# Layer 3's mixture of experts: weights moving past four stationary pooled vectors, four experts in column groups, both image pairs' tokens kept

## The edit

Both pairs' normed tokens are kept (`XN` gets a second half). TensorE's order becomes norm and logits of the first pair, norm and logits of the second, pooling of the first, pooling of the second; VectorE's passes over the first pair's logits stand between the groups of the second pair's norm, and the exponentials of a pair stand inside ScalarE's work for the norm and for the pooling.

The experts run four at a time. In the first product the pooled vectors of an expert, padded to 32 columns, are stationary, and its 128x512 weights move; the four experts write four bands of 32 partitions of one PSUM bank. ScalarE copies the bank out, four 128x128 transposes bring the hidden values back onto the partitions, VectorE adds the bias and ScalarE applies gelu. The second product has the hidden values stationary (32 columns) and 128x128 pieces of the weights moving, again in four bands. The slots of weights are five, each for four experts, and lie in the two halves of `XN` and in `LG`; each is filled once what lay there has been read. The results leave PSUM with one copy per group; 16 small DMAs bring the rows into the order of the output phase, and the second bias is added there.

```diff
@@ -61,7 +61,7 @@
...
     ("ident", P), ("ones", P), ("center", P), ("eps", 1),
-    ("gate", 2 * P), ("gate_b", 1), ("b1", NEXP3 * 4), ("b2", NEXP3),
+    ("gate", 2 * P), ("gate_b", 1), ("b1", NEXP3 * 4), ("b2", P),
 ]
...
@@ -2177,32 +2177,32 @@
...
         QH = HID // P
-        EG = 2
-        XN = sb("XN", [P, 2 * TOK])
+        EG, PADDED = 4, 32
+        NG = NEXP3 // EG
+        NT = TOK // P
+        XN = sb("XN", [P, 2, 2 * TOK])
         SQ = sb("SQ", [P, 4, CH])
         RST = sb("RST", [P, 4, CH])
         PM = sb("PM", [P, 2, TOK])
         LG = sb("LG", [P, TOK])
-        V4 = sb("V4", [P, 4])
+        V4 = sb("V4", [P, 8])
         M8 = sb("M8", [P, 8])
         XT = sb("XT", [P, 2, 3 * P])
-        PO = sb("PO", [P, NB, NEXP3])
-        WR = sb("WR", [P, 2 * 2 * EG * HID])
-        SLOTS, SLOT = 4, 2 * EG * HID
-        def slot(u, part):
-            buf = WR if u < 2 else LG
-            at = u % 2 * SLOT + part * EG * HID
-            return buf[:, at:at + EG * HID]
-        W1 = [slot(u, 0).rearrange("p (e h) -> p e h", e=EG) for u in range(SLOTS)]
-        W2 = [slot(u, 1).rearrange("p (e q m) -> p e q m", e=EG, q=QH) for u in range(SLOTS)]
-        HS = sb("HS", [P, 2, EG, QH, NB])
-        OT = sb("OT", [P, NB, NEXP3])
-        OE = sb("OE", [P, NB, P])
+        PO = sb("PO", [P, NEXP3, PADDED])
+        HT = SQ[:, 0:2, :]
+        HS = SQ[:, 2:4, :].rearrange("p u (e q b) -> p u e q b", e=EG, q=QH)
+        OT = RST[:, :, :].rearrange("p a n -> p (a n)").rearrange("p (n o) -> p n o", o=P)
+        OE = XT[:, :, :].rearrange("p a n -> p (a n)")[:, 0:NB * P].rearrange("p (b o) -> p b o", b=NB)
         PS = ctx.enter_context(nc.psum_tensor("l3f_PS", [P, 8, CH], F32))
+        HALFW = EG * HID
+        SLOT = [XN[:, 0, 0:TOK], XN[:, 0, TOK:], LG[:, :], XN[:, 1, 0:TOK], XN[:, 1, TOK:]]
+        SLOTS = len(SLOT)
+        W1 = [t[:, 0:HALFW].rearrange("p (e h) -> p e h", e=EG) for t in SLOT]
+        W2 = [t[:, HALFW:2 * HALFW].rearrange("p (e q m) -> p e q m", e=EG, q=QH) for t in SLOT]
         loaded = sem("loaded")
         l_mm, l_out, l_max, p_exp, p_rec, p_up = (sem(n) for n in ("l_mm", "l_out", "l_max", "p_exp", "p_rec", "p_up"))
...
+        def gather(engine, g, b):
+            first = (b % 2) * HALF + g
+            engine.dma_start(OE[first:(b % 2 + 1) * HALF:EG, b, :], OT[PADDED * g + b:PADDED * g + b + 1, :, :]
+                             ).then_inc(oe_in, 16)
         block = ctx.enter_context(nc.Block())
         @block.sync
         def _(sp):
             sp.dma_start(W[:, :], pack).then_inc(loaded, 16)
-            for u in range(SLOTS):
-                if u == 2:
+            for n in range(NG):
+                u = n % SLOTS
+                if n == 0:
+                    sp.wait_ge(po_mm, NT)
+                if n == 2:
                     sp.wait_ge(chosen, 2)
-                sp.dma_start(W1[u], w1[:, u * EG:(u + 1) * EG, :]).then_inc(w1_in[u], 16)
-                sp.dma_start(W2[u], w2[:, u * EG:(u + 1) * EG, :, :]).then_inc(w2_in[u], 16)
-            with sp.Fori(1, NG // SLOTS) as gg:
-                for u in range(SLOTS):
-                    at = (gg * SLOTS + u) * EG
-                    sp.wait_ge(h_mm, (gg - 1) * SLOTS + u + 1)
-                    sp.dma_start(W1[u], w1[:, bass.ds(at, EG), :]).then_inc(w1_in[u], 16)
-                    sp.wait_ge(o_mm, (gg - 1) * SLOTS + u + 1)
-                    sp.dma_start(W2[u], w2[:, bass.ds(at, EG), :, :]).then_inc(w2_in[u], 16)
+                if n == 3:
+                    sp.wait_ge(po_mm, 2 * NT)
+                if n >= SLOTS:
+                    sp.wait_ge(h_mm, n - SLOTS + 1)
+                sp.dma_start(W1[u], w1[:, n * EG:(n + 1) * EG, :]).then_inc(w1_in[u], 16)
+                if n >= SLOTS:
+                    sp.wait_ge(o_mm, n - SLOTS + 1)
+                sp.dma_start(W2[u], w2[:, n * EG:(n + 1) * EG, :, :]).then_inc(w2_in[u], 16)
+            sp.wait_ge(oe_zero, 1)
+            sp.wait_ge(o_up, NG)
+            for b in range(NB // 2):
+                for g in range(EG):
+                    gather(sp, g, b)
             for n in range(2 * NB):
                 sp.wait_ge(y_up, (n + 1) * NCH // 2 + 4)
                 at = n * TOK // 2
...
@@ -2270,9 +2284,11 @@
                     ins.then_inc(po_mm, 1)
                 pe.wait_ge(chosen, pr + 1)
+                if pr:
+                    pe.wait_ge(po_up, 1)
                 for t in range(NT):
...
@@ -2280,42 +2296,54 @@
                         pooled(t - 1)
                 pooled(NT - 1)
...
-            pe.wait_ge(po_up, 4)
-            with pe.Fori(0, NG // SLOTS) as gg:
-                def hidden(u):
-                    n = gg * SLOTS + u
-                    pe.wait_ge(w1_in[u], (gg + 1) * 16)
-                    pe.wait_ge(h_b, n + 1)
-                    for e in range(EG):
-                        for q in range(QH):
-                            at = (e * QH + q) * NB
-                            ins = nc.tensor.matmul(PS[:, u % 2, at:at + NB], W1[u][:, e, q * P:(q + 1) * P],
-                                                   PO[:, :, bass.ds(n * EG + e, 1)].rearrange("p b e -> p (b e)"),
-                                                   start=True, stop=True)
-                    ins.then_inc(h_mm, 1)
-                def second(u):
-                    n = gg * SLOTS + u
-                    pe.wait_ge(w2_in[u], (gg + 1) * 16)
-                    pe.wait_ge(h_up, n + 1)
-                    pe.wait_ge(o_up, n + 1)
-                    for e in range(EG):
-                        for q in range(QH):
-                            ins = nc.tensor.matmul(PS[:, 2 + u % 2, e * NB:(e + 1) * NB], W2[u][:, e, q, :],
-                                                   HS[:, u % 2, e, q, :], start=(q == 0), stop=(q == QH - 1))
-                    ins.then_inc(o_mm, 1)
-                hidden(0)
-                for u in range(1, SLOTS):
-                    hidden(u)
-                    second(u - 1)
-                second(SLOTS - 1)
-            pe.wait_ge(o_up, NG + 2)
-            for pr in range(2):
-                nc.tensor.transpose(PS[:, 4 + pr, 0:P], OT[:, 2 * pr:2 * pr + 2, :].rearrange("p b e -> p (b e)"),
-                                    w("ident")).then_inc(oe_mm, 1)
+            normed(0)
+            logits(0)
+            pe.wait_ge(l_out, NCH + 4)
+            normed(1)
+            logits(1)
+            pooling(0)
+            pooling(1)
+            def hidden(n):
+                pe.wait_ge(w1_in[n % SLOTS], (n // SLOTS + 1) * 16)
+                if n >= 2:
+                    pe.wait_ge(h_out, n - 1)
+                for g in range(EG):
+                    ins = nc.tensor.matmul(PS[PADDED * g:PADDED * (g + 1), n % 2, :], PO[:, n * EG + g, :],
+                                           W1[n % SLOTS][:, g, :], start=True, stop=True)
+                ins.then_inc(h_mm, 1)
+            def columns(n):
+                pe.wait_ge(h_out, n + 1)
+                if n >= 2:
+                    pe.wait_ge(h_b, n - 1)
+                for q in range(QH):
+                    ins = nc.tensor.transpose(PS[:, 2 + n % 2, q * P:(q + 1) * P], HT[:, n % 2, q * P:(q + 1) * P],
+                                              w("ident"))
+                ins.then_inc(ht_mm, 1)
+            def second(n):
+                pe.wait_ge(w2_in[n % SLOTS], (n // SLOTS + 1) * 16)
+                pe.wait_ge(h_up, n + 1)
+                if n >= 2:
+                    pe.wait_ge(o_up, n - 1)
+                for q in range(QH):
+                    for g in range(EG):
+                        ins = nc.tensor.matmul(PS[PADDED * g:PADDED * (g + 1), 4 + n % 2, 0:P], HS[:, n % 2, g, q, :],
+                                               W2[n % SLOTS][:, g, q, :], start=(q == 0), stop=(q == QH - 1))
+                ins.then_inc(o_mm, 1)
+            pe.wait_ge(po_up, 2)
+            hidden(0)
+            for n in range(NG):
+                if n + 1 < NG:
+                    hidden(n + 1)
+                columns(n)
+                if n >= 1:
+                    second(n - 1)
+            second(NG - 1)
             pe.wait_ge(oe_up, NB)
             for n in range(NB * NCH):
                 b, j = divmod(n, NCH)
...
-                        act.wait_ge(po_mm, pr * NT + t - 1)
-                    nc.scalar.copy(XT[:, t % 2, :], PS[:, 4 + t % 2, 0:3 * P]).then_inc(t_out, 1)
+                nc.scalar.activation(PM[:, pr, :], LG[:, :], ACT.Exp, bias=V4[:, 4 * pr:4 * pr + 1],
+                                     accum_out=V4[:, 4 * pr + 1:4 * pr + 2]).then_inc(p_exp, 1)
+            def take_turned(pr, t):
+                act.wait_ge(t_mm, pr * NT + t + 1)
+                if pr or t >= 2:
+                    act.wait_ge(po_mm, pr * NT + t - 1)
+                nc.scalar.copy(XT[:, t % 2, :], PS[:, 4 + t % 2, 0:3 * P]).then_inc(t_out, 1)
+            for g in range(4):
...
+            take_logits(0)
+            for g in range(4):
```

(180 more changed lines are left out.)

## The computation

```python
def _L3_ffn_ref(x, gate_w, gate_b, weight1, weight2):
    B, S, D, E, H, O, K = (512, 2048, 128, 64, 512, 128, 8)
    Bn, Sn, Dn = x.shape
    logits = jnp.einsum('bsd,ed->bse', x, gate_w) + gate_b
    probs = jax.nn.softmax(logits, axis=1)
    vals, idx = jax.lax.top_k(probs.transpose(0, 2, 1), K)
    topv = vals.transpose(0, 2, 1)
    topi = idx.transpose(0, 2, 1)
    flat_idx = topi.reshape(Bn, K * E)
    gathered = jnp.take_along_axis(x, flat_idx[:, :, None], axis=1)
    gathered = gathered.reshape(Bn, K, E, Dn)
    pooled = jnp.einsum('bked,bke->bed', gathered, topv)
    ones = jnp.ones((E, Bn, 1), dtype=x.dtype)
    h = jnp.concatenate([pooled.transpose(1, 0, 2), ones], axis=-1)
    h = jax.nn.gelu(jnp.einsum('ebd,edh->ebh', h, weight1), approximate=False)
    h = jnp.concatenate([h, ones], axis=-1)
    out = jnp.einsum('ebh,eho->ebo', h, weight2)
    out = out.transpose(1, 0, 2)
    weighted = jnp.einsum('beo,bke->bkeo', out, topv).reshape(Bn, K * E, O)
    outputs = jnp.zeros((Bn, Sn, O), dtype=x.dtype)
    outputs = outputs.at[jnp.arange(Bn)[:, None], flat_idx].add(weighted)
    return outputs

t = t + _L3_ffn_ref(_ln_t(t), ...)   # _ln_t: layer norm over the channels
```

## Baseline

| | |
|---|---|
| time before, median of 3 runs | 7036.9 us (7023.29 to 7044.16) |
| the profiled execution's own time | 7022.78 us |
| its span | 7021.0 us |
| mean granted clock of TensorE | 0.847 |
| busy: TensorE matmuls, its weight loads | 73%, 31% of the span |
| busy: VectorE, ScalarE, GpSimd | 75%, 51%, 58% of the span |
| `layer3_ffn` | from about 6555 us to the end |

### Profiler output for the unedited kernel

One profiled execution on the slowest core, in us unless ns is written; L12 is line 12 of the kernel. 1 busy time (PEld: TensorE's weight loads), 2 busy tenths in 40 slices (PEclk: granted clock), 3 DMA queues, 4 the chain that ended last, 5 costly groups with the idle time before them and its releaser, 6 DMA issues. The chain is left out here.

```text
span 7021.0 us, 68695 instructions
## 1 busy us (share of the span) xinstructions
PE 5096.6 (73%) x17990; PEld 2144.5 (31%) x17990; DVE 5256.4 (75%) x4668; ACT 3585.2 (51%) x6117; POOL 4055.2 (58%) x2153
## 2 busy tenths in 40 slices
PE   6666656666666666666666657787789899899789
PEld 2221112221112221112221113344444433444468
DVE  7999987999988999978999975555556522799421
ACT  5666656666656666656665654435521165322430
POOL 5889955989855988856988942010045500567200
PEclk8887878888878888878988778888889999999875
DMA  5777755777755777745777741000000000000024
GB/s 156 183 177 178 179 137 147 178 175 183 182 134 144 179 179 182 183 132 141 184 180 182 183 119 45 0 6 1 0 7 0 10 0 0 1 0 0 15 79 148
DMA packets 222662, 756.69 MB, mean 108 GB/s; under 512 B 32896, under 2 KB 33024, under 8 KB 219264
## 3 DMA queue, kind: packets, MB, share of 16 engines
q1 hardware_dynamic: 222336, 753.09, 41.8%
HBM read 633.42 MB, written 67.11 MB: 100 GB/s over the span
## 5 line engine op out<-in xcount | busy, mean ns | idle before, releaser
L931 POOL TENSOR_TENSOR l_R<-l_R 128x1024 f32<-128x1024 f32 x1024 | 2392.5, 2357 | 333.5 <-DMA l_R<-l_du 296.6
L1041 DVE TENSOR_TENSOR_SCAN l_PS<-l_PS,l_HL,l_R 128x1024 f32<-128x1024 f32 x896 | 2107.4, 2352 | 189.4 <-ACT l_PS L747 116.7
L396 PE MATMUL l_PS<-l_S,l_SEL 96*128 96x512 bf16 x2048 | 754.0, 457 | 1381.0 <-ACT l_HL L760 1247.7
L747 ACT ACTIVATE l_PS<-l_PS,l_A 128x512 f32<-128x512 f32 x2048 | 1268.5, 658 | 871.8 <-PE l_PS L396 871.7
L1047 DVE TENSOR_TENSOR l_R<-l_PS,l_R 128x1024 f32<-128x1024 f32 x896 | 1097.4, 1225 | 31.0
L396 PEld LDWEIGHTS l_PS<-l_S,l_SEL 96*128 96x128 bf16 x2048 | 137.1, 103 | 2169.1 <-ACT l_HL L760 1912.7
L426 PE MATMUL l_PS<-l_R,l_W 128*32 128x512 f32 x4096 | 611.8, 724 | 19.7 <-DVE l_R L1047 19.6
L367 PE MATMUL l_PS<-l_R,l_W 128*128 128x512 f32 x1024 | 587.9, 704 | 12.4 <-ACT l_MID L735 9.6
L1734 POOL TENSOR_TENSOR l2f_H<-l2f_PR 128x512 f32<-128x512 f32 x128 | 161.8, 1264 | 713.4 <-DVE l2f_PR L1817 707.8
L2047 POOL TENSOR_TENSOR l3a_H<-l3a_SQ 128x512 f32<-128x512 f32 x128 | 274.7, 2146 | 458.6 <-DVE l3a_SQ L2147 458.6
L760 ACT COPY l_HL<-l_PS 128x1 f32<-128x1 f32 x896 | 144.3, 161 | 462.3 <-DVE l_R L1047 460.0
(11 more groups left out here) (347 smaller groups left out, 8930.4 us busy)
## 6 DMA issues: line engine op xcount, KB each, us to landing
l_R<-l_du SPq DMA_DIRECT2D x1024, 512.0 KB, 6.4
l_du<-l_R SPq DMA_DIRECT2D x64, 512.0 KB, 2.9
l_R<-l_u SPq DMA_DIRECT2D x56, 512.0 KB, 9.7
l_R<-xT SPq DMA_DIRECT2D x8, 2048.0 KB, 7.9
l_u<-l_R SPq DMA_DIRECT2D x32, 512.0 KB, 4.3
l_S<-l_HI SPq DMA_DIRECT2D x256, 64.0 KB, 2.3
l_S<-l_MID SPq DMA_DIRECT2D x256, 64.0 KB, 5.5
l_S<-l_LO SPq DMA_DIRECT2D x256, 64.0 KB, 6.0
```

The costliest lines, as they stand in the source:

```text
L396: nc.tensor.matmul(PS[:, 2 * (n % 2) + h, :], SEL[0:96, r * P:(r + 1) * P], S[:, k % 2, q, h * CH:(h + 1) * CH], start=True, stop=True).th ...
L747: ins = nc.scalar.activation(bank, bank, ACT.Exp, scale=A[:, k * NG + g:k * NG + g + 1])
L931: nc.gpsimd.tensor_tensor(DBU[n % BRING], DUB[n % DRING], BB[k % 2], ALU.mult).then_inc(dbu_up, 1)
L1041: nc.vector.tensor_tensor_scan(to[:, ::turn], h[:, ::turn], DBU[n % BRING][:, ::turn], HL[:, k * NG + g:k * NG + g + 1], ALU.mult, ALU.add ...
```

## Forecast, written ahead of the run

The prediction took the expert stage to be bound by TensorE before and by DMA after. Savings of 140 (experts) and 38 (reordering) less 5 (gather) gave 173, so 6865 us, range 6828 to 6915.

## On the chip

The edit saved 2.7% of the run time.

| | before | after |
|---|---|---|
| time, median of four runs | 7036.56 us (7023.29 to 7044.16) | 6842.36 us (6840.97 to 6849.30) |
| ratio, 95% interval | | 0.9728 (0.9712 to 0.9743) |
| span of the profiled execution | 7021.0 us | 6839.2 us |
| first norm to the experts | 207.7 us | 161.5 us |
| experts | 216.2 us | 70.3 us |

The account below looks back on a forecast made before the run.

Parts of the forecast that it names:

- the reordering: Norm to pooling: two VectorE and ScalarE chains hidden under TensorE work, 48 us less, of which 38 saved after delays.
- the expert stage: Mixture of experts: 218 us with the hand-over to the output phase falls to 78 us, 140 saved.
- the gather: Between experts and output phase: 16 small DMAs in place of two transposes add some 5 us, an estimate.
- weights that move in column bands instead of being loaded: Expert products: weights move in four bands, as line 426 does, where eight records take 1.2 us of busy TensorE.
- The DMA as the new bound: Experts: 2.1 MB need 6 us at 350 GB/s; 13 x 5.8 us and a tail of 3 remain, 78 us.
- TensorE's time: Experts: four experts need about 3.6 us at a good clock, 5 to 6 at 0.50, four turns some 1 us.
- The exponentials: ScalarE's norm and pooling work: two exponentials of 3.7 us now stand in it, reducing what the new order saves.
- The output phase: End of the kernel: unchanged, 30.8 us for TensorE.
- The rival: Experts: bands run one after another at 0.50, 16 us a group, stage 255, time 7045 us; same 0.03, slower 0.03.

## Afterwards

### Why the prediction was right, and where its terms were off

The forecast was 6865 us with a range of 6828 to 6915; the kernel took 6842.36 us. Its frame held: the experts were bound by TensorE before and are bound by the DMA after, and the reordering takes the choice of the tokens off the path. Several terms were off in size: the expert stage and the reordering each gained 6 to 8 us more than forecast and the gather cost 1 us more, so that the traces give 186 us where the forecast had 173. The reason that it gave for TensorE's gain, weights that move in column bands instead of being loaded, was incomplete: it left the clock open, which by itself turned out to be worth 101 of 216 us.

**Main cause.** The expert stage went from 216.2 to 70.3 us, which is 146 of the 186 us that `layer3_ffn` lost. Before, TensorE loaded 128x128 pieces of weights to move four columns past each, all the time busy and at a granted clock of 0.50. Two things ended that, and both were measured by themselves:

- *The clock.* With the old form of the products left as it was and the moving side widened from 4 to 128 columns, of which four are used, the clock rose to 1.00 and the stage fell to 114.7 us (the whole kernel to 6917.5 us). With the new form and all experts in one band, the stage took 122.4 us, also at 1.00. Without the turns that the new form needs (0.58 us a group, 9 us in all) that is 113 us, so moving a piece of weights was no cheaper here than loading it at the same clock: the swap of the two sides alone bought the clock.
- *The bands.* With the four experts side by side in four bands the first product of a group took 0.96 us instead of 3.43, and the second 1.01 instead of 3.61, where the DMA did not hold them up. That took the stage from 122.4 to 70.3 us, and it would have gone to 40.3 us, had the weights come faster: with half the bytes loaded it did.

Taken in this order the clock with the swap gave 94 us and the bands 52; no run has the bands at a granted clock of 0.50 throughout.

The swap is also what makes the bands possible: 32 padded columns of vectors fit into a band, 128 columns of weights don't. The Trainium skill pairs such a swap with column tiling, fourfold for 32 columns (TensorEngine Tiling (Array Packing), "When to Use Tiling"). The trace agrees, with 3.6 times in both products (3.43 / 0.96 and 3.61 / 1.01).

**The DMA as the new bound: right, its rate too low.** The forecast scaled the old 154 GB/s at a share of 0.44 up to 350 GB/s at a full one, and so came to 78 us for the stage. The loads ran at 421 GB/s with the share at 1.01: the last 13 groups of 2.1 MB took 65 us, 5 us of TensorE followed where 3 were forecast, and the stage took 70.3. In the kernel before, two loads of 512 KB went out in every 6.8 us and landed 3.4 to 3.9 us after their issue; the share of a queue used in that way did not scale to a full one. (A group of 2.1 MB at 350 GB/s is 6.0 us; the forecast multiplied 5.8, and with 6.0 it would have had 81 us for the stage.) The Trainium skill has 341 GB/s for one transfer of 1 MB and 425 for one of 16 MB, both issued from GpSimd (DMA: Bandwidth & Descriptors, "Measured (HBM→SBUF, 128 partitions, SWDGE, issued from GpSimd)"). The trace agrees with the second, for loads of 1 MB that follow each other on SyncE's queue.

**TensorE's time: right side of the bound, too high.** 3.6 us for four experts were forecast at a good clock, and 5 to 6 at 0.50. With half the bytes loaded, four experts took 2.5 us at 1.00. The estimate came from the column bands of layer 0, where eight records take 1.2 us of busy TensorE, and charged 1 us for the four turns, which adds up to 3.4 and not 3.6; here eight records took 0.96 us and the turns 0.59. The mean of layer 0 mixes clocks: such a record was busy for 0.14 us in a stretch of 100 us with a mean granted clock of 0.80, for 0.18 us in the next with 0.74, and took 0.12 us here at 1.00.

**The reordering: right, 38 us forecast, 46 between the traces of before and after, and 44 to 49 with the old order put back.** Two chains of VectorE and ScalarE, 24.3 us each, went off the path. The step that was mis-sized is what that pays back: 10 us were forecast, and 2.4 remained. The exponentials of the first pair cost 3.7 us as forecast, those of the second only 2.7 us of pooling, and VectorE's passes between the groups of the norm delayed nothing that the chain shows. What the forecast left out is that TensorE no longer idles for 24 us ahead of each pooling. Behind such an idle the first six matmul records of a pooling took 1.54 us, and three of them 0.34 later on; over the stretch from the first norm to the experts the granted clock was 0.96 instead of 0.85, and the two poolings together took about 3 us less beside that wait (56.0 us before, 53.3 after). Another 1.2 us lie in the first pair's norm and are not owed to the new order, as they were also gained with the old order put back.

**The gather: 5 us forecast, 6 measured** (8.3 us from the last product to the output phase instead of 2.3). In the chain, seven issues on ScalarE's queue, 0.6 to 0.8 us each, a landing of 1.9 us and four additions on VectorE stand one after the other there.

**The output phase: unchanged as forecast, with a cost inside it that the forecast did not see.** TensorE took 30.8 us for it before and 30.5 after. In both kernels it starts at a low clock: at 0.50 over its first 5 us before, right behind the experts, and at 0.61 over its first 7 us after, behind the 8.3 us in which TensorE idles for the gather. In the old form with 128 columns moving it ran at 1.00 throughout and took 27.75 us. So the gather's idle may cost some 3 us more than its own length; that is an estimate from these three times, and no run here leaves the gather out.

**The rival.** Four bands that run one after the other were priced at 16 us for a group and 7045 us. With one band a group took 7.6 us and the kernel 6893.5 us. The work had been counted right in that price, but it kept the clock of the old form, 0.50, where the new form had 1.00.

### What to carry to other kernels

A TensorE that is busy all the time can still be at half its clock, so read the granted clock of the stage beside its busy time, before counting instructions; here the low clock was 101 of 216 us, and wider moving operands got it back. Where a few vectors meet many weights, holding the vectors stationary pays through the column bands; moving and loading the weights cost alike here at the same clock (113 and 115 us for all experts). Once such a stage is bound by its loads, check that by loading fewer bytes; here half the bytes took the stage from 70 to 40 us, and what was left was TensorE's own time.

### What the runs showed of the hardware

With 128x128 weights loaded for every matmul and TensorE busy throughout, its granted clock stayed at 0.50 (1.2 GHz) with 4 and with 64 moving columns, and was 1.00 (2.4 GHz) with 128. In the run with 64 columns it was 1.00 in the pooling ahead of the experts, 0.75 over the 5 us in which they began and 0.50 for the 212 us behind, in which TensorE and its weight loads were busy all the time. What the chip goes by in granting it isn't settled by these runs.

One queue of 1 MB loads, kept full, moved 421 GB/s at a DMA share of 1.01; with 512 KB pieces on the same queue (half of each group's weights) it was 341 GB/s at a share of 0.87, but there TensorE set the pace, busy for 40.26 of 40.30 us, and the queue was not kept full. In the kernel before, 512 KB pieces moved 136 GB/s at a share of 0.39 over the experts. So GB/s divided by the share came to 349, 392 and 417 in these three, and a share below 1 did not tell what a full queue would move.
